# First layer norm of every tile by VectorE's statistics; part of the second normalisation moves to Pool

## The edit

VectorE computes mean and variance of tiles 0 to 13 with `bn_stats` and `bn_aggr`, in place of an accumulated sum on VectorE and a squaring pass on ScalarE. Pool normalises tiles 0 to 11 for the second layer norm, which VectorE did, and the second half of tile 15, which ScalarE's queue then stores. For tile 15 the eight relus are split 4 and 4 between ScalarE and VectorE (5 and 3 before), with a second bias column, and the order of the last product follows. The sum of tile 14 is made in two halves around `sev(15)`. At the start the last cast of x is done in two halves.

```diff
@@ value product, TensorE and VectorE
+                        if kc == 7 and b == 0 and vt == 0 and i == 2:
+                            t.wait_ge(vX0, 9)
-                v.tensor_copy(xT3[:, kc, 0:512], x0f[:, kc * 512:(kc + 1) * 512]).then_inc(vX0, 1)
+                for c in range(0, 512, 256 if kc == 7 else 512):
+                    w = 256 if kc == 7 else 512
+                    v.tensor_copy(xT3[:, kc, c:c + w],
+                                  x0f[:, kc * 512 + c:kc * 512 + c + w]).then_inc(vX0, 1)
@@ gpsimd
+            for it in range(12):
+                g.wait_ge(vNm2, it + 1)
+                g.wait_ge(aRs2, it + 1)
+                g.tensor_scalar(xsl(it), xsl(it), nmean[:, 16 + it:17 + it],
+                                rstd[:, 16 + it:17 + it], ALU.add, ALU.mult).then_inc(gZ, 1)
+            g.wait_ge(vBn, 7)
+            g.wait_ge(vMv, 3)
+            g.wait_ge(aRt, 3)
+            g.tensor_scalar(xsl(15)[:, 512:1024], xsl(15)[:, 512:1024], mv[:, 2, 0:1],
+                            rstd[:, 31:32], ALU.subtract, ALU.mult).then_inc(gZ, 1)
@@ ffn_g_last
-                for n, k in enumerate((0, 5, 1, 6, 2, 7, 3, 4)):
+                for n, k in enumerate((0, 4, 1, 5, 2, 6, 3, 7)):
...
@@ resid
                 v.scalar_tensor_tensor(xsl(it), xsl(it), 2.0, pair(SLOT["r", it]),
-                                       ALU.mult, ALU.add,
-                                       accum_out=ysum[:, it:it + 1]).then_inc(vY, 1)
+                                       ALU.mult, ALU.add).then_inc(vY, 1)
                 v.wait_ge(vY, it + 1)
-                v.tensor_scalar(nmean[:, it:it + 1], ysum[:, it:it + 1], -1.0 / D, None,
-                                ALU.mult).then_inc(vNm, 1)
+                for h in range(2):
+                    v.bn_stats(bsa[:, it % 2, 6 * h:6 * h + 6],
+                               xsl(it)[:, 512 * h:512 * h + 512]).then_inc(vBa, 1)
+                v.wait_ge(vBa, 2 * it + 2)
+                v.bn_aggr(mva[:, it, :], bsa[:, it % 2, :]).then_inc(vNm, 1)
@@ vrelu; relu alike on ScalarE with range(NRA - it // 15)
-                for k in range(NRA, 8):
+                for k in range(NRA - it // 15, 8):
@@ VectorE's order
-                if s >= 4:
-                    norm2(s - 4)
...
             for s in range(LATE, NT):
                 resid(s - 2)
                 zpre(s - 3)
-                norm2(s - 4)
                 sev(s - 2)
...
             moments(1, 3, 5)
+            zsum_half(14, 0)
             sev(15)
+            zsum_half(14, 1)
             vrelu(15)
-            zsum(14)
+            zmean_halves(14)
             gev(15)
-            zmean(14)
             zpre_half(15, 0)
             zpre_half(15, 1)
             moments(2, 2, 7)
             norm2_half(15, 0)
-            norm2_half(15, 1)
@@ stat1 on ScalarE
-                if it >= 1:
-                    a.wait_ge(aSq, it)
-                a.activation(junk[:, :], xsl(it), AF.Square, bias=nmean[:, it:it + 1],
-                             scale=1.0, accum_out=ssq[:, it:it + 1]).then_inc(aSq, 1)
-                a.wait_ge(aSq, it + 1)
-                a.activation(lnv[:, it:it + 1], ssq[:, it:it + 1], AF.Ln,
-                             bias=eps[:, 0:1], scale=1.0 / D).then_inc(aLn, 1)
+                a.activation(lnv[:, it:it + 1], mva[:, it, 1:2], AF.Ln,
+                             bias=eps[:, 0:1], scale=1.0).then_inc(aLn, 1)
@@ stores
+            a.wait_ge(gZ, 13)
+            a.dma_start(out=z_h[15 * 128:16 * 128, 512:1024],
+                        in_=xsl(15)[:, 512:1024]).then_inc(sZst, 16)
```

More of the change, by code:

```diff
@@ L116, in build_nc @@
     b2c = sbl("b2c", [M, 1], F32)
-    b2x = sbl("b2x", [M, 1], F32)
+    b2x = sbl("b2x", [M, 2], F32)
     nb1 = sbl("nb1", [128, 8], F32)
@@ L187, in build_nc @@
     pRh, pOh, vBn, vMv = sem("pRh"), sem("pOh"), sem("vBn"), sem("vMv")
-    vRh, vZh, aRl, aRt, aNb, aZ = sem("vRh"), sem("vZh"), sem("aRl"), sem("aRt"), sem("aNb"), sem("aZ")
+    vBa, vRh, vZh, aRl, aRt, aNb, aZ, gZ = (
+        sem("vBa"), sem("vRh"), sem("vZh"), sem("aRl"), sem("aRt"), sem("aNb"), sem("aZ"), sem("gZ"))
     vBr, pBv, aBv = sem("vBr"), sem("pBv"), sem("aBv")
@@ L485, in _ @@
                             in_=xt_h[1, kc, :, :]).then_inc(sX1[kc], 16)
-            s.wait_ge(vX0, 8)
+            s.wait_ge(vX0, 9)
             s.dma_start(out=winf, in_=win_h).then_inc(sWin, 16)
@@ L502, in build_nc @@
         bst = sbr("bst", [128, 3, 18], F32)
+        bsa = sbr("bsa", [128, 2, 12], F32)
+        mva = sbr("mva", [128, 16, 2], F32)
         mv = sbr("mv", [128, 3, 2], F32)
@@ L635, in ffn_g_last @@
             def ffn_g_last(it):
-                for n, k in enumerate((0, 5, 1, 6, 2, 7, 3, 4)):
-                    if k < NRA:
+                for n, k in enumerate((0, 4, 1, 5, 2, 6, 3, 7)):
+                    if k < NRA - 1:
                         t.wait_ge(aH, NRA * it + k + 1)
                     else:
-                        t.wait_ge(vH, (8 - NRA) * it + k - NRA + 1)
+                        t.wait_ge(vH, (8 - NRA) * it + k - NRA + 2)
                     ins = t.matmul(g15_ps, w2d[:, k * 128:(k + 1) * 128],
@@ L651, in _ @@
                                start=(k == NRA), stop=(k == 7))
+            for k in range(NRA - 1, 8):
+                ins = t.matmul(ps[:, BANK7 + 1:BANK7 + 2], w2d[:, k * 128:(k + 1) * 128],
+                               b1h[:, k:k + 1], start=(k == NRA - 1), stop=(k == 7))
             ins.then_inc(pB2, 1)
@@ L782, in gev @@
                                 (g15_ps if it == 15 else g_ps)[0:M, :],
-                                b2x[:, 0:1], None, ALU.add).then_inc(vG, 1)
+                                b2x[:, it // 15:it // 15 + 1], None, ALU.add).then_inc(vG, 1)
             def vrelu(it):
@@ L807, in zmean, with zsum_half, zmean_halves @@
                                 None, ALU.mult).then_inc(vNm2, 1)
+            def zsum_half(it, h):
+                v.wait_ge(pO, it + 1)
+                v.scalar_tensor_tensor(half(xsl(it), h), half(xsl(it), h), rstd[:, it:it + 1],
+                                       half(pair(SLOT["o", it]), h), ALU.mult, ALU.add,
+                                       accum_out=ysum[:, 16 + it + h:17 + it + h]
+                                       ).then_inc(vZp, 1)
+            def zmean_halves(it):
+                v.wait_ge(vZp, it + 2)
+                v.tensor_scalar(nmean[:, 16 + it:17 + it], ysum[:, 16 + it:17 + it],
+                                ysum[:, 17 + it:18 + it], -1.0 / D,
+                                ALU.add, ALU.mult).then_inc(vNm2, 1)
             def half(a, h):
@@ L845, in norm2_half @@
                                 rstd[:, 16 + it:17 + it], ALU.subtract, ALU.mult).then_inc(vZ, 1)
[L847 to L850, removed]
             v.wait_ge(pB2, 1)
-            v.tensor_tensor(b2x[:, :], b2c[:, :], ps[0:M, BANK7:BANK7 + 1],
+            v.tensor_scalar(b2x[:, :], ps[0:M, BANK7:BANK7 + 2], b2c[:, 0:1], None,
                             ALU.add).then_inc(vB1, 1)
@@ L973, in relu @@
                     a.wait_ge(pG, it - 1)
-                for k in range(NRA):
+                for k in range(NRA - it // 15):
                     a.activation(HT[:, (it % 2) * D + k * 128:(it % 2) * D + (k + 1) * 128],
@@ L1018, in _ @@
                 if it == NT - 1:
[L1019 to L1022, removed]
+                    s.wait_ge(vZ, 1)
+                    s.dma_start(out=z_h[it * 128:(it + 1) * 128, 0:512],
+                                in_=xsl(it)[:, 0:512]).then_inc(sZst, 16)
                     break
@@ L1026, in _ @@
                 else:
-                    s.wait_ge(vZ, it + 1)
+                    s.wait_ge(gZ, it + 1)
                 s.dma_start(out=z_h[it * 128:(it + 1) * 128, :], in_=xsl(it)).then_inc(sZst, 16)
```

## The computation

```python
# per core: x [2048, 1024]; Wq, Wk, Wv [1024, 1024]
q, k, val = x @ Wq + bq, x @ Wk + bk, x @ Wv + bv
logits = where(j > i, -inf, q @ k.T)
probs  = softmax(logits, axis=queries) / 32        # over i, for each key j
x = layernorm(x + (x + probs @ val))               # first layer norm
s = x @ Win + bin                                  # [2048, 64]
h = relu(s[..., None] * W1 + b1)                   # [2048, 64, 16]
g = einsum("btmh,mh->btm", h, W2) + b2
x = layernorm(x + (g @ Wout + bout))               # second layer norm
```

## The kernel as it stood

| what | value |
|---|---|
| median of 3 runs | 320.12 us (320.06 to 320.56) |
| profiled execution, its own time | 321.04 us |
| its span on the slowest core (core 3) | 319.5 us |
| spans of the 8 cores | 316.7 to 319.5 us |
| TensorE (PE) busy | 297.6 us, 93% |
| VectorE (DVE) busy | 156.5 us, 49% |
| ScalarE (ACT) busy | 153.3 us, 48% |
| Pool busy | 18.7 us, 6% |

### Profiler output for the unedited kernel

The page is one execution under the profiler, slowest core; times in us unless marked ns, Lnnn a source line. Parts: engine busy times, 40 slices in busy tenths (PEclk is TensorE's granted clock), DMA queues, the critical chain, the costliest instruction groups (busy, mean ns, idle before and its releaser), DMA issues.

```text
span 319.5 us, 5932 instructions; the slowest of 8 cores (316.7 to 319.5 us)
## 1 busy us (share of the span) xinstructions
PE 297.6 (93%) x2069; PEld 150.6 (47%) x2069; DVE 156.5 (49%) x374; ACT 153.3 (48%) x331; POOL 18.7 (6%) x35
## 2 busy tenths in 40 slices
PE   3769999999999999999999999999999999999950
PEld 0224444444457456445554555554554555555530
DVE  1243333342010004355656966864664676768764
ACT  4347100000422230544767677576655776766753
POOL 0003990000000000000000000000000000000000
PEclk9999999999999999999999999999999999999975
DMA  6999999999700692000000321330231231111113
GB/s 161 318 318 286 155 157 166 163 162 163 120 2 2 170 294 98 0 0 2 1 2 0 132 93 47 128 128 36 103 131 69 68 131 69 67 68 66 69 66 132
DMA packets 16255, 34.68 MB, mean 109 GB/s; under 512 B 2465, under 2 KB 4513, under 8 KB 16226
## 3 DMA queue, kind: packets, MB, share of 16 engines
q1 hardware_dynamic: 10016, 25.44, 23.7%
q0 software_dynamic: 6208, 8.86, 19.1%
q10 hardware_dynamic: 2, 0.00, 0.0%
HBM read 34.76 MB, written 8.39 MB: 135 GB/s over the span
## 4 chain that ended last, share of the span: by engine, by line
PE 89%; DMA 3%; SPq 3%; DVE 1%; issue 1%; ACT 1%; DVEq 0%; ACTq 0%
PE ps L544 18%; PE ps L588 17%; PE ps L235 15%; PE ps L560 13%; PE ps L278 9%; PE ps L358 4%; DMA Kp_sb<-wv 3%; PE ps L628 2%; PE ps L618 2%; SPq L476 1%; PE ps L371 1%; SPq L478 1%; PE ps L601 1%; PE ps L572 1%; PE ps L576 1%
## 5 line engine op out<-in xcount | busy, mean ns | idle before, releaser
L235 PE MATMUL ps<-wv_sb,xT_sb 128*128 128x512 bf16 x256 | 59.3, 392 | 6.2 <-DVE xT_sb L390 3.9
L544 PE MATMUL ps<-xT_sb,Kp_sb 128*128 128x512 bf16 (+3 forms) x320 | 62.1, 347 | 0.0
L588 PE MATMUL ps<-V_sb,P_sb 128*128 128x512 bf16 x256 | 61.3, 379 | 0.0
L235 PEld LDWEIGHTS ps<-wv_sb,xT_sb 128*128 128x128 bf16 x256 | 24.9, 99 | 41.0 <-issue 13.9
L560 PE MATMUL ps<-xT_sb,B_sb 128*128 128x512 bf16 x192 | 43.4, 379 | 0.0
L544 PEld LDWEIGHTS ps<-xT_sb,Kp_sb 128*128 128x128 bf16 x320 | 29.2, 98 | 27.3 <-issue 0.7
L975 ACT ACTIVATE HT_sb<-ps,b1x_sb,w1c_sb 128x128 bf16<-128x128 f32 x80 | 29.7, 460 | 25.2 <-PE ps L612 25.2
L467 ACT ACTIVATE B_sb<-ps 128x1024 bf16<-128x1024 f32 x8 | 7.9, 1026 | 60.3 <-PE ps L278 60.3
L396 DVE TENSOR_TENSOR V_sb<-ps,bvb_sb 128x512 bf16<-128x512 f32 x32 | 19.9, 683 | 33.1 <-PE ps L235 33.1
L588 PEld LDWEIGHTS ps<-V_sb,P_sb 128*128 128x128 bf16 x256 | 23.9, 98 | 25.0
L920 ACT ACTIVATE P_sb<-ps,eb_sb 128x1024 bf16<-128x1024 f32 (+7 forms) x24 | 20.7, 863 | 22.4 <-DVE eb_sb L724 22.3
(11 more groups left out here) (112 smaller groups left out, 259.0 us busy)
## 6 DMA issues: line engine op xcount, KB each, us to landing
xs_sb<-x SPq DMA_DIRECT2D x16, 512.0 KB, 4.6
z<-xs_sb SPq DMA_DIRECT2D x15, 512.0 KB, 2.8
Kp_sb<-wv SPq DMA_DIRECT2D x16, 256.0 KB, 9.7
P_sb<-xt SPq DMA_DIRECT2D x16, 256.0 KB, 10.0
xT_sb<-xt POOLq DMA_DIRECT2D x8, 256.0 KB, 9.9
wkT_sb<-wkT POOLq DMA_DIRECT2D x8, 256.0 KB, 21.3
wqT_sb<-wqT POOLq DMA_DIRECT2D x8, 256.0 KB, 22.2
P_sb<-wvT POOLq DMA_DIRECT2D x1, 2048.0 KB, 41.9
```

The lines of the kernel that those rows point to most:

```text
L235: return t.matmul(ps[:, k * 1024 + vt * 512:k * 1024 + vt * 512 + 512], xT[:, kc * T + tt * 128:kc * T + tt * 128 + 128], wv[:, kc * D + v ...
L544: ins = t.matmul(ps[:, BASE[k] + s0:BASE[k] + s0 + sw], Kp[:, kc * T + jc * 128:kc * T + jc * 128 + 128], xT[:, kc * T + i0 + s0:kc * T + ...
L588: ins = t.matmul(ps[:, k * 1024 + vt * 512:k * 1024 + vt * 512 + 512], P[:, o:o + 128], V[:, jc * VS + vt * 512:jc * VS + vt * 512 + 512], ...
```

## Forecast, written ahead of the run

TensorE was taken to bound the kernel up to about 304 us, then a serial chain over all engines; 320.1 + 1.5 (new waits) - 0.5 (tail gains) = 321.1 us, range 319.2 to 322.8.

## Measured

The edit cost 2.7% of the run time.

The changed kernel takes 328.99 us (328.33 to 329.29), against 320.15 us before (four runs of each): the ratio is 1.0273, with a 95% interval of 1.0257 to 1.029. It is slower by 8.8 us, where 321.1 us in a range of 319.2 to 322.8 had been forecast.

What follows compares the result with a forecast made beforehand.

Steps and rivals of the forecast that it cites:

- 1.5 us of new waits: Last four attention steps: TensorE waits about 0.5 us in each of the last three and 0.1 in the one before.
- VectorE's order has hardly any slack in steps 12 to 15: Last four attention steps: slack nearly gone, the transposes' weight load starting at 291.60 after the eviction's end at 291.48.
- the eviction which the transposes read: End of VectorE's order in the last four steps: 1.59 us in, 0.96 out, so it moves by about 0.6 us.
- only the last four steps count: Attention: new waits were counted for the last four steps alone, some 1.5 us, and for no earlier step.
- ScalarE's square, which leaves, is beside the order: First layer norm: the square ran beside VectorE's order, not in it, so no time was credited for its removal.
- the relus split 4 and 4 give 0.3 us: Tail: the split shortens ScalarE's 1.86 us by 0.37, partly lost to half of tile 14's sum; gain 0.3 us.
- the finer cast at the start gives nothing: Start: counted as nothing, because TensorE waits for ScalarE's weight cast behind it.
- the last half on Pool gives 0.2 us: Tail: last normalisation, 1.00 us for two halves, shared with Pool and stored from two queues; gain 0.2 us.
- Pool's twelve normalisations could slow VectorE: Second layer norm of tiles 0 to 11: if Pool's work slows VectorE's, the kernel ends near 322.5 us.

## Looking back

### Why the prediction was wrong

The main cause of the 8.8 us is the statistics' time on VectorE, two passes of 0.69 us and an aggregate of 0.21 us for each of the tiles 0 to 13: they delay the second layer norm's sum, and TensorE has to wait for the PSUM buffer that this sum frees. The steps lost 7.4 us where 1.5 us of new waits had been forecast. With the first layer norm put back to ScalarE's squares, and all else changed, the kernel took 321.56 us instead of 328.99. With one pass in place of two it took 324.63 us. The second cause is Pool's normalisation of the last half tile: with it on VectorE again, and stored from SyncE's queue, the kernel took 327.11 us.

- **That VectorE's order has hardly any slack in steps 12 to 15, so that a longer order stalls TensorE.** Right. Those steps lose 3.86 us, where 1.5 us had been put.
- **That the eviction which the transposes read is what TensorE waits for, later by 0.6 us, 1.5 us in all.** This step failed. The eviction did move by 0.65 us from the residual on, as worked out. But TensorE waits earlier in the step: the scores need a PSUM buffer that VectorE's second-layer-norm sum frees, and before the change they began only 0.15 to 0.54 us after that sum in the steps 13 to 15. The normalisation that left VectorE stood behind the sum, so its 0.81 us were no credit there. That its leaving does help the eviction shows with the twelve normalisations back on VectorE: the steps 12 to 15 then lose 4.8 us in the trace, 0.9 us more. The sum moved by the full 1.4 us. The scores of the steps 13 to 15 wait 0.8 to 1.4 us each where 0.5 us had been put. Only in step 12, which lost 0.35 us where 0.1 had been put, is there no such wait; there the transposes' weight load sits idle 0.32 us until the eviction is done, as had been said for all four.
- **That only the last four steps count.** Wrong by omission. In the steps 4 to 7 the key product needs a buffer freed by the same sum, which moved by 1.4 us there too; these steps lost 0.33, 1.14, 1.08 and 1.01 us, 3.56 us where nothing had been put. The wait list of the kernel before shows no wait at these places; it does not show how near one is. The sum's end against the start of the matmuls that reuse its buffer does: in the trace of before the gap is 0.57 to 1.20 us in the steps 4 to 7 and 0.15 to 0.54 us in the steps 13 to 15, and 3.1 to 3.9 us in the steps 8 to 11, which lost nothing. Where TensorE waits the gap is 0.15 us, so what is over that is slack. Taking it from 1.4 us gives an estimate of 1.4, 1.3 and 1.0 us for the steps 13 to 15, which lost 1.37, 1.27 and 0.88.
- **That ScalarE's square, which leaves, is beside the order.** Right, and more so than said: the square ran on ScalarE while VectorE made the sum. Against the kernel with the squares put back, the replacement takes 16 us off ScalarE's busy time (152.6 to 136.3) and puts 19 us onto VectorE's (147.5 to 166.5), the engine that TensorE then waits for. Moving the statistics behind the sum does not help: that kernel took 329.43 us, since VectorE then idles 1.21 us for the root and TensorE waits for the eviction.
- **That the relus split 4 and 4 give 0.3 us.** Right: from the last tile's transposes to its sum it is 4.18 us before and 3.79 us after.
- **That the finer cast at the start gives nothing.** Right: the first transposes start at 153.71 us before and 153.85 us after on the slowest cores, and over the eight cores the differences run from 1.6 us earlier to 2.0 us later, so no gain can be told.
- **That the last half on Pool gives 0.2 us.** Wrong in sign. Pool takes 2.35 us where VectorE does both halves in 1.00 us, and the last store's issue ends 3.19 us after ScalarE's root where it was 1.73 us. At the end of the slowest core's span 1.06 us of this is left: 5.57 us from the root, 4.51 us before. No row before had a Pool time for such work, and a gain was put all the same.
- **That Pool's twelve normalisations could slow VectorE.** This was the forecast's worse case, 322.5 us, and it is not what made the kernel slower: with them back on VectorE it took 329.53 us, the same within the intervals.

Together, from the traces: 0.15 us up to the first transposes, 7.4 us lost in the steps, 0.4 us back at the relus and 1.06 us lost at the end, 8.2 us. That is the difference of the two spans; the medians differ by 8.8 us.

### What to carry to other kernels

When work is added to an engine beside a saturated TensorE, list for each buffer that this engine frees when it is freed and when the next matmuls into it start; the smallest of these gaps, less what is left of it where TensorE does wait (0.15 us here), is the slack, and it can lie in stages where no wait is shown. Credit work taken away only to what stands behind it in the engine's order. Work that goes to an engine with no measured row should not be on the last chain before its time is known.

### What the runs showed of the hardware

Pool took 1.19 us for the normalisation of 128x1024 in the steps, VectorE 0.81 us before, but 2.35 us for the 128x512 of the last half, and still 2.07 us when VectorE was kept idle beside it. What in the instruction makes it slow was not tried. The Trainium skill, "Perfetto Trace Analysis", section "Optimizing GPSIMD Operations", says that this engine is generally the slower one; the rows agree, but they do not go by size.

Three of VectorE's probability scalings fell onto a Pool normalisation, here the second of them:

```profile
237.59 1.20 POOL L537 TENSOR_SCALAR xs_sb<-xs_sb,nmean_sb,rstd_sb 128x1024 f32<-128x1024 f32 x1 [10.36 <-ACT rstd_sb L973]
238.18 0.85 DVE L773 TENSOR_SCALAR P_sb<-P_sb,R_sb 128x896 bf16<-128x896 bf16 x1
```

The scaling took 0.85 us, and 0.45 us before and with the normalisations on VectorE; it ended 0.24 us after Pool. The three together lost 0.9 us, in steps that had room for it. The Trainium skill, "SBUF — State Buffer", section "Who interferes with whom", says that VectorE in its faster two-port modes and Pool lock one another out of a shared port pair. The longer scalings fit that, but no run shows the mode in which they ran, and an end 0.24 us after Pool's is earlier than a full 0.45 us behind a lock.
